# Second normalisation of a graph network's transition taken from the first's statistics, half of its rows made during the product before it

## The chip, the cores and the metric

One NeuronCore of a Trainium2 chip runs the whole program in one launch. The metric is device time in microseconds (us), the median of several executions. The core has five engines with a queue each: TensorE (PE, matrix products; PEld is its weight load), VectorE (DVE), ScalarE (ACT), GpSimd (POOL) and SyncE (SP, which starts most DMAs). They meet at semaphores.

## The reference

Four graph layers in a row on 4096 nodes with 128 features, each with a residual and a normalisation over the features. Only the transition from the first layer to the second matters here:

```python
def _layernorm(x, axis=-1, eps=1e-05):
    m = jnp.mean(x, axis=axis, keepdims=True)
    v = jnp.var(x, axis=axis, keepdims=True)
    return (x - m) / jnp.sqrt(v + eps)
...
x = _layernorm(x + _L0_gnn_ref(x, adj, adj, W1, f1, W2, f2), axis=-1)
x = _layernorm(x + _L1_gnn_ref(x, adj, ff0_w, ff1_w, attn_w, g1, b1, g2, b2), axis=-1)
...
x_norm = _ln(x, g1, b1)
...
    h = x_norm @ ff0_w[i].T
    s_src = h @ attn_w[i, :c]
    s_dst = h @ attn_w[i, c:]
    e = jax.nn.leaky_relu(s_src[:, None] + s_dst[None, :])
    e = jnp.where(mask, e, jnp.float32(NEG))
    atten = jax.nn.softmax(e, axis=1)
    att = atten @ h + x
```

The last lines are the attention layer's, for each of two heads i. So after the last of four products with the 4096 x 4096 matrix `adj`, the sum X is normalised (that is x, the residual of the attention layer), and x is normalised again with a scale g1 and a shift b1 (the layer's input V).

## The kernel before

Features are kept in 32 row tiles of 128 nodes: X and V are [128, 32, 128], and OT is the transposed form of V, [128, 4096]. Tiles are handled in eight groups of four, since four 128 x 128 transposes fill one PSUM bank of 512 words. The helper `misc` hands out banks 4 to 7 in turn; `ms_full` counts banks that TensorE has filled and `ms_free` banks that their reader has emptied. Before a bank is used again TensorE waits for its reader.

**The first layer** (`first_layer`, L740 on TensorE, L1091 on ScalarE, L1456 on VectorE) makes four products. Each runs over two halves of the columns and four uses of the four 2 MB buffers A0 to A3 a half, so 32 uses of 31 us in all, numbered u = 0 to 31. In each use, beside 64 matmuls of L756, a second job is carried along in eight chunks c = 0 to 7 (it lists each node's neighbours for the last layer). TensorE ranks a chunk (L727), ScalarE evicts it (L1006), VectorE compares it (L1426), TensorE turns it (L737), and VectorE takes its greatest entries (L1444). A third job makes weights for the third layer: VectorE cuts (L1377) and corrects (L1390, L1393), ScalarE takes Ln, Exp, Square and Exp (L1024, L1027, L1036, L1040). Each engine has one order of all this, written out by hand by the value of c. In the fourth product the results of a half are transposed and added to X by VectorE (L1484) at the end of uses 27 and 31.

**Between the layers** the helper `normalise` works in two parts. On VectorE (L1490) it takes bn_stats of 32 tiles (L1495), bn_aggr of 32 (L1498), variance plus epsilon (L1500), then waits for ScalarE's square root (L1154), then the reciprocal (L1502) and minus mean times scale (L1503), and applies them to the even groups (L1507). ScalarE applies them to the odd groups (L1158). It is called for X in place, then for V from X. TensorE waits group by group for V, transposes it (L704), and ScalarE evicts it into OT with g1 and b1 (L1172). When all eight groups are in, TensorE computes each node's scores from OT (L820, 32 products with 4 columns, two instructions each), and VectorE copies them (L1537). Then come the first source rows (L828), extremes over all nodes (L1539 to L1552) and a flag that chooses one of two branches. In the branch taken ScalarE makes tables (L1230, L1233) and rows (L1185, L1241), and TensorE starts the attention product (L871) when its last source row is done.

Of the kernel before, what the change touches and what calls it, by code (L numbers as in the profile page):

```python
# [47 lines left out]
def program(nc, x, xT, adj, adjT, W1, f1, W2, f2, ff0, ff0T, ff1T, attc, g1, b1, g2, b2,  # L48
            L2W, L2B, mu, sigma, L3W, L3b, out):
    with ExitStack() as ctx:  # L50
# [47 lines left out]
        def bank(k, n=BANK):  # L98
            return PS[:, k * BANK:k * BANK + n]
# [23 lines left out]
        cand_out = sem("cand_out")  # L123
        dv = sem("dv")
        ln_var = sem("ln_var")
        ln_std = sem("ln_std")
# [550 lines left out]
        def _(pe):  # L677
# [135 lines left out]
            last.then_inc(ms_full, 1)  # L813
            transposes(lambda t: V[:, t, :], norm=2)
            turned_from = ms.n - 8
            pe.wait_ge(sr_made, 1)
            for t in range(NT):
                if t % 4 == 0:
                    pe.wait_ge(ms_free, turned_from + t // 4 + 1)
                last = pe.matmul(bank(0)[:, 4 * t:4 * t + 4], OT[:, t * P:(t + 1) * P], RH[:, 2 * P + 1:2 * P + 5],  # L820
                                 start=True, stop=True)
            last.then_inc(d_full, 1)
            pe.wait_ge(srt_made, 1)
# [57 lines left out]
            for k in range(2):  # L881
                src = V[:, :, :] if k == 0 else OT[:, :].rearrange("p (t c) -> p t c", c=P)
                transposes(lambda t: src[:, t, :], norm=3 + k)
            drain()
# [5 lines left out]

            transposes(lambda t: X[:, t, :], norm=5)
            drain()
# [30 lines left out]

            transposes(lambda t: X[:, t, :], norm=6)
            drain()
# [64 lines left out]
        def _(act):  # L990
# [76 lines left out]
            def rows_to(v, h, scale):  # L1067
# [14 lines left out]
                act.sem_inc(v_ready, 1)  # L1082

            def first_layer(p, func, rows=None):
# [142 lines left out]
            with act.Else():  # L1227
# [7 lines left out]
                for q in range(4):  # L1235
                    for g in range(2 * q, 2 * q + 2):
                        row_tiles(g)
                    act.wait_ge(ms_free, ms.n)
                    for k in range(2):
                        w = W[:, k, q * QC:(q + 1) * QC]  # L1240
                        act.activation(w, w, ACT.Exp, scale=-0.99).then_inc(w_made, 1)  # L1241
                for q in range(4):
                    summed(q)
            OTr = OT[:, :].rearrange("p (t c) -> p t c", c=P)
            for k, rows in enumerate((V, OTr)):
                normalise(3 + k, rows, rows, k)
                turned(QT[:, k, :], cols[:, 2:3], cols[:, 3:4])
                act.sem_inc(qt_made, 1)
# [26 lines left out]
            for k in range(3):  # L1275
                guess(k, 0, 0)
            normalise(5, X, X)

# [38 lines left out]
            ms.n += 8  # L1317
            normalise(6, X, X)

# [7 lines left out]
            for h in range(2):  # L1327
# [11 lines left out]
                for e in range(3):  # L1339
                    if e == 0:  # L1340
                        act.wait_ge(rows_made, 4 * h + 4)
                    else:
# [3 lines left out]
                        .then_inc(part_a, 1)  # L1346
            normalise(7, X, X)

        @block.vector
        def _(dve):  # L1350
# [104 lines left out]
            after(did(dve.tensor_tensor(cols[:, 12:13], cols[:, 10:11], cols[:, 11:12], ALU.mult)))  # L1455
            dve.sem_inc(inv_made, 1)  # L1456
            for u in range(USES_L2):
                h, it = u // ITERS % 2, u % ITERS
                for c in range(8):
# [15 lines left out]
                    if c == 5 and u < USES_L2 - 1:  # L1475
                        mask01(u + 1, 0)
                for c in range(6, 8):
                    greatest8(u, c)
                if u >= 6 * ITERS and it == ITERS - 1:
                    dve.wait_ge(x_in, 32)  # L1480
                    for k in range(4):
                        dve.wait_ge(ms_full, 4 * h + 8 * 4 + k + 1)
                        xx = X[:, 16 * h + 4 * k:16 * h + 4 * k + 4, :]
                        dve.tensor_tensor(xx, xx, bank(4 + k).rearrange("p (t c) -> p t c", c=P), ALU.add)\  # L1484
                            .then_inc(ms_free, 1)
                if u < USES_L2 - 1:
                    s_kept(u + 1)
# [25 lines left out]
            def add_misc(n0):  # L1513
# [6 lines left out]
                dve.wait_ge(ms_free, n0 + 8)  # L1520

            dve.wait_ge(consts, 20)
            normalise(X, X)
            dve.sem_inc(x_ready, 1)


            dve.wait_ge(sr_made, 1)
# [4 lines left out]
            ins.then_inc(srt_made, 1)  # L1532
            normalise(V, X)
            dve.sem_inc(v_ready, 1)
# [58 lines left out]
            def attended(q, r):  # L1593

                dve.wait_ge(f_full, 3 * q + r + 1)
                first, n = 6 * r, min(6, 16 - 6 * r)
                at = (4 * (q % 2) + 2 * (r % 2)) * BANK
# [399 lines left out]
```

## Time and profile before

| | |
|---|---|
| median of 3 executions | 2599.84 us (2598.88 to 2600.26) |
| the profiled execution | 2597.01 us |
| its span in the trace | 2595.4 us |
| TensorE busy | 2395.7 us, 92% |
| VectorE busy | 1972.0 us, 76% |
| ScalarE busy | 989.0 us, 38% |
| mean granted TensorE clock | 0.965 |

The span is the time from the first to the last instruction of one profiled execution, and busy time is the part of it in which an engine worked. The granted clock is given as a share of full speed: 1.00 is 2.4 GHz and 0.50 is 1.2 GHz. The trace also has a chain of waits, which follows the last instruction back to what released it, and so on to the start.

### The profile page before, as it was taken

What the parts mean: (1) busy time and instruction counts of PE and PEld (TensorE: products, weight loads), DVE (VectorE), ACT (ScalarE), POOL (GpSimd) and SP (SyncE); (2) the same over time, 40 slices, a digit from 0 to 9 for tenths busy, and PEclk for the clock granted to TensorE, in tenths of its full rate; (3) what the DMA queues carried; (4) which work ended last, traced back from release to release, by engine and by line L of the source; (5) the groups of instructions that cost most, each with busy time, mean ns of one, the idle gap of its engine ahead of it and who ended that gap; (6) DMA issues with size and microseconds to landing.
All of it is one profiled execution on the core that took longest, in us unless ns stands there. A gap on an engine that the chain in (4) does not pass through costs nothing.

```text
span 2595.4 us, 23820 instructions
## 1 busy us (share of the span) xinstructions
PE 2395.7 (92%) x7889; PEld 1135.1 (44%) x7889; DVE 1972.0 (76%) x3474; ACT 989.0 (38%) x1069; POOL 306.0 (12%) x397
## 2 busy tenths in 40 slices
PE   8999999999999999589999997599979999899993
PEld 4444444444444444244444443443435444333442
DVE  5786786767676776759999997776766653899987
ACT  6575665656565454530000002878861011000001
POOL 3000000000000000000000000000000005775240
PEclk9999999999999999789999998799999999999997
DMA  9989898989899988414343432066655787544521
GB/s 363 345 308 353 304 353 311 345 314 338 327 337 345 336 322 335 180 66 157 134 162 133 159 130 114 34 243 260 274 241 227 299 315 270 140 126 136 147 64 33
DMA packets 117073, 608.65 MB, mean 235 GB/s; under 512 B 11040, under 2 KB 15936, under 8 KB 62304
## 3 DMA queue, kind: packets, MB, share of 16 engines
q1 hardware_dynamic: 92016, 513.89, 53.6%
q0 software_dynamic: 19040, 51.31, 6.3%
q10 hardware_dynamic: 5904, 42.01, 3.9%
q8 instruction: 63, 1.03, 0.2%
q14 instruction: 50, 0.41, 0.0%
HBM read 522.95 MB, written 84.21 MB: 234 GB/s over the span
## 4 chain that ended last, share of the span: by engine, by line
PE 66%; DVE 14%; ACT 11%; issue 6%; DMA 2%; POOL 1%; SPq 0%; ACTq 0%; DVEq 0%; POOLq 0%
PE PS L756 28%; PE PS L871 17%; PE PS L965 8%; PE PS L942 5%; DVE OT L1889 4%; PE PS L727 2%; PE PS L737 2%; DVE st L1495 2%; ACT R L1270 2%; DVE R L1766 2%; DVE R L1773 1%; ACT R L1292 1%; POOL V L670 1%; ACT X L1158 1%; DVE R L1434 1%
## 5 line engine op out<-in xcount | busy, mean ns | idle before, releaser
L756 PE MATMUL PS<-A,V 128*128 128x512 f32 x1024 | 490.2, 601 | 0.0
L756 PE MATMUL PS<-A,R 128*128 128x512 f32 x1024 | 489.9, 601 | 0.0
L871 PE MATMUL PS<-R 128*128 128x512 f32 x1024 | 441.1, 592 | 0.0
L942 PE MATMUL PS<-A,R 128*128 128x512 fp8e4 x1536 | 340.2, 382 | 22.4 <-DVE OT L1889 20.8
L1656 DVE SCALAR_TENSOR_TENSOR R<-R,Mt 128x1024 f32<-128x1024 f32 x256 | 322.8, 1280 | 17.9 <-PE PS L871 17.5
L1889 DVE TENSOR_TENSOR OT<-OT,PS 128x2048 f32<-128x2048 f32 x126 | 287.9, 2285 | 33.3 <-PE PS L942 31.0
L1006 ACT ACTIVATE R<-PS,cols 128x512 bf16<-128x512 f32 x256 | 173.3, 677 | 334.9 <-PE PS L727 334.7
L871 PEld LDWEIGHTS PS<-R 128*128 128x128 f32 x1024 | 193.9, 190 | 240.6 <-issue 238.2
L1426 DVE TENSOR_SCALAR R<-R 128x512 bf16<-128x512 bf16 x256 | 73.7, 290 | 280.7 <-ACT R L1006 280.3
L756 PEld LDWEIGHTS PS<-A,R 128*128 128x128 f32 x1024 | 185.3, 191 | 169.1 <-issue 165.8
L756 PEld LDWEIGHTS PS<-A,V 128*128 128x128 f32 x1024 | 185.1, 191 | 168.7 <-issue 165.4
L942 PEld LDWEIGHTS PS<-A,R 128*128 128x128 bf16 x1536 | 145.7, 98 | 216.9 <-DVE OT L1889 49.2
L1444 DVE MAX8 R<-PS 128x8 bf16<-128x128 f32 x1024 | 223.1, 281 | 0.3
L965 PE MATMUL PS<-A,V 128*128 128x512 f32 x512 | 220.2, 592 | 0.0
L1200 ACT ACTIVATE A<-PS 128x512 f32<-128x512 f32 x16 | 8.3, 602 | 439.7 <-PE PS L871 439.7
L1154 ACT ACTIVATE rstd<-rstd 128x32 f32<-128x32 f32 x7 | 1.6, 229 | 420.0 <-DVE rstd L1500 420.0
L662 POOL DMA_INDIRECT R<-table_d,R x156 | 149.5, 958 | 83.1 <-issue 45.7
L965 PEld LDWEIGHTS PS<-A,V 128*128 128x128 f32 x512 | 97.1, 190 | 121.2 <-issue 121.0
L1434 DVE TENSOR_SCALAR R<-R 128x2048 fp8e4<-128x2048 bf16 x128 | 149.8, 1211 | 0.0
L737 PEld LDWEIGHTS PS<-diagb,R 128*128 128x128 bf16 x1024 | 78.3, 98 | 152.6 <-issue 144.5
L625 POOL DMA_DIRECT2D onehot_d<-R x64 | 34.7, 542 | 934.5 <-DVE R L1434 932.2
L913 PE MATMUL PS<-A,V 128*128 128x512 f32 x256 | 113.3, 601 | 4.7 <-DMA A<-s_d 4.7
(251 smaller groups left out, 2678.6 us busy)
## 6 DMA issues: line engine op xcount, KB each, us to landing
A<-in_adjT SPq DMA_DIRECT2D x200, 2048.0 KB, 8.4
onehot_d<-R POOLq DMA_DIRECT2D x128, 256.0 KB, 7.2
A<-s_d SPq DMA_DIRECT2D x16, 2048.0 KB, 12.8
A<-onehot_d SPq DMA_DIRECT2D x32, 1024.0 KB, 6.7
s_d<-R ACTq DMA_DIRECT2D x16, 1024.0 KB, 7.6
s_d<-OT ACTq DMA_DIRECT2D x16, 1024.0 KB, 7.7
s_d<-X ACTq DMA_DIRECT2D x8, 1024.0 KB, 10.1
A<-in_adjT SPq DMA_DIRECT2D x8, 1024.0 KB
```

The lines of the kernel that those rows point to most:

```text
L662: pool.indirect_dma_start(G[:, g_at[t] + e, :], None, table_d, bass.IndirectOffsetOnAxis(ap=ORD[:, t, e:e + 1], axis=0))\
L737: last = pe.matmul(bank(6 + c % 2)[:, k * P:(k + 1) * P], Kb[:, g % 3, k * P:(k + 1) * P], diagb[:, :], start=True, stop=True)
L756: ins = pe.matmul(bank(k), v[:, blk(h, it, b ^ swapped(p)) + jj, :], A[b][:, jj * HALF + k * BANK:jj * HALF + (k + 1) * BANK], start=it == ...
L871: last = pe.matmul(agg_bank(q, k, e), Y[:, k, s, :], QA[:, n % 4, e * BANK:(e + 1) * BANK], start=s == 0, stop=s == NT - 1)
L913: ins = pe.matmul(bank(4 * h + k), V[:, (16 * h + 8 * n) % NT + j, :], rhs, start=n % ITERS == 0 and i == 0, stop=n % ITERS == ITERS - 1 a ...
L942: last = pe.matmul(bank(4 * (g % 2) + i), OP[:, e, j, :], hot[:, k, j % HOTS, i * BANK:(i + 1) * BANK], start=e == 0, stop=e == 2)
L965: ins = pe.matmul(bank(4 * h + k), V[:, blk(h, u % ITERS, b) + jj, :], A[b][:, jj * HALF + k * BANK:jj * HALF + (k + 1) * BANK], start=u % ...
L1006: act.activation(ZB[:, w, s * BANK:(s + 1) * BANK], bank(4 + c % 2), ACT.Abs, bias=cols[:, 7:8])\
L1434: dve.tensor_scalar(SB[:, w, k, :], ZB[:, w, :], HALF_SPAN + 1.5 - k, None, ALU.is_equal, saturate=False).then_inc(sb_made, 1)
L1444: last = dve.max(m8[:, w, 4 * s + k, :], bank(6 + c % 2)[:, k * P:(k + 1) * P])
L1656: dve.scalar_tensor_tensor(out=QA[:, n % 4, :], in0=W[:, k, q * QC:(q + 1) * QC], scalar=cj[:, k, s:s + 1], in1=Mt[:, s % 2, :], op0=ALU.m ...
L1889: dve.tensor_tensor(half, half, src, ALU.max).then_inc(px_free, 1)
```

## The change

- Statistics of X are taken once, in slot 0. The scale of the second normalisation comes from the same variance v: 1/sqrt(v(1 + eps) + eps^2), in slot 1. V is made straight from the unnormalised X, and `normalise` is not called for X or V here.
- The first 16 tiles (h = 0) are done inside the fourth product: statistics in use 28 on VectorE (`x_stats`, chunks 0, 2, 5, 7), aggregates in use 29 (`x_spread(0)`), square roots at the end of use 29 on ScalarE (`roots(0)`), scales in use 30 (`x_scales(0)`), and V's groups 0 to 3 on ScalarE in use 30 after chunks 2, 4, 6 and 7 (`v_rows`).
- The other 16 follow the last addition: ScalarE makes V's groups 5 and 7, VectorE groups 4 and 6.
- TensorE transposes groups 0 to 3, computes their scores, and then alternates transposes of groups 4 to 7 with scores (`turn_rows`, `scores`).
- X is normalised later, all on ScalarE: tiles 0 to 15 after OT is complete, tiles 16 to 31 after the rows and exponentials of the branch. VectorE waits for both (`x_act`) ahead of its first use of X in the attention.

```diff
@@ TensorE @@
-            transposes(lambda t: V[:, t, :], norm=2)
...
-            for t in range(NT):
-                if t % 4 == 0:
-                    pe.wait_ge(ms_free, turned_from + t // 4 + 1)
...
+            def turn_rows(g):
+
+                if g < 4:
+                    pe.wait_ge(v_act, g + 1)
+                elif g % 2 == 0:
+                    pe.wait_ge(v_dve, g // 2 - 1)
+                else:
+                    pe.wait_ge(v_act, g // 2 + 3)
+                m = misc()
+                for k in range(4):
+                    last = pe.transpose(m[:, k * P:(k + 1) * P], V[:, 4 * g + k, :], ident[:, :])
+                last.then_inc(ms_full, 1)
...
+            for g in range(4):
+                turn_rows(g)
+            for g in range(4):
+                scores(g)
+            for g in range(4, 8):
+                turn_rows(g)
+                if g > 4:
+                    scores(g - 1)
+            scores(7).then_inc(d_full, 1)
@@ ScalarE @@
+            def roots(h):
+
+                act.wait_ge(v_var, h + 1)
+                r = rstd[:, :, 16 * h:16 * h + 16]
+                act.activation(r, r, ACT.Sqrt).then_inc(v_std, 1)
+
+            def v_rows(g):
+
+                act.wait_ge(v_mean, g // 4 + 1)
+                for t in range(4 * g, 4 * g + 4):
+                    ins = act.activation(V[:, t, :], X[:, t, :], ACT.Identity, scale=rstd[:, 1, t:t + 1],
+                                         bias=st6[:, 1, t, 0:1])
+                ins.then_inc(v_act, 1)
...
+                        if u == USES_L2 - 3 and c == 7:
+                            roots(0)
+                        if u == USES_L2 - 2 and c in (2, 4, 6, 7):
+                            v_rows([2, 4, 6, 7].index(c))
...
-            normalise(1, X, X)
...
-            normalise(2, V, X)
-            turned(OT, cols[:, 0:1], cols[:, 1:2])
+            turned_half(0)
+            roots(1)
+            for g in (5, 7):
+                v_rows(g)
+            turned_half(1)
+            act.wait_ge(ms_free, ms.n)
             act.sem_inc(ot_ready, 1)
+            act.wait_ge(v_act, 6)
+            x_rows(0)
...
+                act.wait_ge(v_dve, 2)
+                x_rows(1)
                 for q in range(4):
                     summed(q)
@@ VectorE @@
+            def x_stats(g):
+
+                dve.wait_ge(ms_free, 8 * 4 + g + 1)
+                for t in range(4 * g, 4 * g + 4):
+                    did(dve.bn_stats(st6[:, 0, t, :], X[:, t, :]))
+
+            def x_spread(h):
...
+                dve.tensor_scalar(rstd[:, 1, tt], mv[:, 0, tt, 1], 1.0 + EPS, EPS * EPS, ALU.mult, ALU.add)\
+                    .then_inc(v_var, 1)
...
+                    if u == USES_L2 - 4 and c in (0, 2, 5, 7):
+                        x_stats([0, 2, 5, 7].index(c))
+                    if u == USES_L2 - 3 and c == 1:
+                        x_spread(0)
+                    if u == USES_L2 - 2 and c == 0:
+                        x_scales(0)
...
+                    if h == 1:
+                        for g in range(4, 8):
+                            x_stats(g)
+                        x_spread(1)
...
+            x_scales(1)
+            for g in (4, 6):
+                for t in range(4 * g, 4 * g + 4):
+                    ins = dve.tensor_scalar(V[:, t, :], X[:, t, :], mv[:, 0, t, 0:1], rstd[:, 1, t:t + 1],
+                                            ALU.subtract, ALU.mult)
+                ins.then_inc(v_dve, 1)
...
-            normalise(X, X)
...
-            normalise(V, X)
```

Three places of the engines' orders show it. The line numbers are those of each kernel, and what a row waits for stands in brackets. First TensorE, between the layers. Before, the last of the transposes (from V into PSUM) stand here and then the scores (from OT):

```order
L704 MATMUL PS<-ident,V 128x128 [waits ms_free,ln_act]
L704 MATMUL PS<-ident,V 128x128 x3
L704 MATMUL PS<-ident,V 128x128 [waits ms_free,ln_dve]
L704 MATMUL PS<-ident,V 128x128 x3
L704 MATMUL PS<-ident,V 128x128 [waits ms_free,ln_act]
L704 MATMUL PS<-ident,V 128x128 x3
L820 MATMUL PS<-RH,OT 128x4 [waits ms_free,sr_made]
L820 MATMUL PS<-RH,OT 128x4 x3
L820 MATMUL PS<-RH,OT 128x4 [waits ms_free]
L820 MATMUL PS<-RH,OT 128x4 x3
```

In the changed kernel, from the scores of the first groups on (L831 transposes, L843 scores):

```order
L843 MATMUL PS<-RH,OT 128x4 [waits ms_free]
L843 MATMUL PS<-RH,OT 128x4 x3
L831 MATMUL PS<-ident,V 128x128 [waits ms_free,v_dve]
L831 MATMUL PS<-ident,V 128x128 x3
L831 MATMUL PS<-ident,V 128x128 [waits ms_free,v_act]
L831 MATMUL PS<-ident,V 128x128 x3
L843 MATMUL PS<-RH,OT 128x4 [waits ms_free]
L843 MATMUL PS<-RH,OT 128x4 x3
L831 MATMUL PS<-ident,V 128x128 [waits ms_free,v_dve]
L831 MATMUL PS<-ident,V 128x128 x3
L843 MATMUL PS<-RH,OT 128x4 [waits ms_free]
L843 MATMUL PS<-RH,OT 128x4 x3
```

The score products no longer stand behind all eight transposed groups: from group 4 on, each group's scores stand behind the next group's transposes.

Second ScalarE, from the constants of the attention layer (RH and R from PSUM) to the branch, before:

```order
L1164 ACTIVATE RH<-PS 128x4 [waits ms_full,s_out1,s_out0]
L1165 ACTIVATE R<-PS 128x2x128
L1154 ACT_TABLE_LOAD
L1154 ACTIVATE rstd<-rstd 128x32 [waits ln_var]
L1158 ACTIVATE X<-X,st,rstd 128x128 [waits ln_mean]
L1158 ACTIVATE X<-X,st,rstd 128x128 x15
L1154 ACTIVATE rstd<-rstd 128x32 [waits ln_var]
L1158 ACTIVATE V<-X,st,rstd 128x128 [waits ln_mean]
L1158 ACTIVATE V<-X,st,rstd 128x128 x15
L1172 ACTIVATE OT<-PS,cols 128x512 [waits ms_full] x8
L1205 TENSOR_LOAD R [waits ms_free,flag_made]
```

and in the changed kernel:

```order
L1222 ACTIVATE RH<-PS 128x4 [waits ms_full,s_out1,s_out0]
L1223 ACTIVATE R<-PS 128x2x128
L1238 ACTIVATE OT<-PS,cols 128x512 [waits ms_full] x4
L1121 ACT_TABLE_LOAD
L1121 ACTIVATE rstd<-rstd 128x2x16 [waits v_var]
L1127 ACTIVATE V<-X,st,rstd 128x128 [waits v_mean]
L1127 ACTIVATE V<-X,st,rstd 128x128 x3
L1127 ACTIVATE V<-X,st,rstd 128x128 [waits v_mean]
L1127 ACTIVATE V<-X,st,rstd 128x128 x3
L1238 ACTIVATE OT<-PS,cols 128x512 [waits ms_full] x4
L1134 ACTIVATE X<-X,st,rstd 128x128 [waits ms_free,v_act]
L1134 ACTIVATE X<-X,st,rstd 128x128 x15
```

Four of the eight evictions into OT (L1238) have moved ahead of the square root with its table load (L1121), only two groups of V (L1127) are left here, and the rows of X (L1134) stand behind the last eviction.

Third ScalarE in use 30 of the product, in the changed kernel (L1039 evicts a chunk, L1073 is the Exp of the third job, L1127 the new rows of V):

```order
L1039 ACTIVATE R<-PS,cols 128x512 [waits y_done]
L1069 ACTIVATE R<-R,cols 128x2048 [waits s_newton]
L1039 ACTIVATE R<-PS,cols 128x512 [waits y_done]
L1073 ACTIVATE R<-R 128x2048 [waits s_square]
L1127 ACTIVATE V<-X,st,rstd 128x128 [waits v_mean]
L1127 ACTIVATE V<-X,st,rstd 128x128 x3
L1039 ACTIVATE R<-PS,cols 128x512 [waits y_done]
L1076 DMA s_d<-R 128x2048 [waits s_exp]
L1047 ACTIVATE R<-R 128x16x8 [waits m8_done]
L1127 ACTIVATE V<-X,st,rstd 128x128 [waits v_mean]
L1127 ACTIVATE V<-X,st,rstd 128x128 x3
```

The new rows stand between two evictions of chunks, so the chunk behind them is evicted later.

## Rows read from the trace of the kernel before

**Rows 1.** The page's part 4: chain of waits, share of the span by line.

```profile
PE PS L756 28%; PE PS L871 17%; PE PS L965 8%; PE PS L942 5%; DVE OT L1889 4%; PE PS L727 2%; PE PS L737 2%; DVE st L1495 2%; ACT R L1270 2%; DVE R L1766 2%; DVE R L1773 1%; ACT R L1292 1%; POOL V L670 1%; ACT X L1158 1%; DVE R L1434 1%
```

**Rows 2.** Busy by stretch: PE, PEld, DVE, ACT, POOL (count); clock, DMA share, GB/s.

```profile
940.00:1064.00 124.00, 123.71 (x411) 56.67 (x410) 85.04 (x191) 63.74 (x65) 8.12 (x15) 1.00 0.88 327
...
1077.50:1101.00 23.50, 3.37 (x16) 3.13 (x16) 18.00 (x102) 13.12 (x34) 0.00 (x0) 0.56 0.00 0
1101.00:1141.40 40.40, 32.15 (x116) 21.36 (x117) 12.99 (x28) 20.29 (x32) 0.00 (x0) 0.75 0.05 13
```

**Rows 3.** Chain of waits, in order: start us, us, engine, tile, line, count.

```profile
1067.79 6.29 DVE st L1495 x32
...
1074.11 2.23 DVE mv L1498 x32
...
1077.47 6.27 ACT X L1158 x16
...
1094.34 6.27 ACT V L1158 x16
...
1115.22 5.36 PE PS L828 x8
...
1122.64 0.47 ACTq L1205
```

**Rows 4.** Timeline, ScalarE: start us, us, line, operation, tiles, count [idle before].

```profile
1069.89 1.28 ACT L1154 ACT_TABLE_LOAD   x1
...
1100.51 5.42 ACT L1172 ACTIVATE OT<-PS,cols 128x512 f32<-128x512 f32 x8
```

**Rows 5.** Timeline, VectorE, scales and rows of V.

```profile
1093.70 0.35 DVE L1502 RECIPROCAL rstd<-rstd 128x32 f32<-128x32 f32 x1 [0.29 <-ACT rstd L1154]
1094.09 0.22 DVE L1503 SCALAR_TENSOR_TENSOR st<-mv,rstd 128x32 f32<-128x32 f32 x1
1094.20 4.19 DVE L1507 TENSOR_SCALAR V<-X,mv,rstd 128x128 f32<-128x128 f32 x16
```

**Rows 6.** Timeline, TensorE: 16 transposes at either clock.

```profile
1064.27 2.03 PE L783 MATMUL PS<-ident,OT 128*128 128x128 f32 x16 [0.56 <-ACT OT L1110]
...
1095.36 3.37 PE L704 MATMUL PS<-ident,V 128*128 128x128 f32 x16 [26.05 <-DVE V L1507]
```

**Rows 7.** Stretches of 2 us: twice the scores (L820), then the source rows (L828).

```profile
1106.00:1108.00 2.00, 2.00 (x20) 2.00 (x19) 0.00 (x0) 0.00 (x0) 0.00 (x0) 1.00 0.00 0
1112.00:1114.00 2.00, 2.00 (x11) 2.00 (x11) 0.00 (x0) 0.00 (x0) 0.00 (x0) 0.50 0.00 0
1118.00:1120.00 2.00, 2.00 (x5) 0.77 (x5) 0.00 (x0) 0.00 (x0) 0.00 (x0) 0.81 0.00 0
```

**Rows 8.** Timeline, ScalarE, use 30 of the product.

```profile
1002.89 0.69 ACT L1006 ACTIVATE R<-PS,cols 128x512 bf16<-128x512 f32 x1 [5.14 <-PE PS L727]
...
1007.24 1.28 ACT L1024 ACT_TABLE_LOAD   x1
1008.54 2.00 ACT L1024 ACTIVATE R<-R,cols 128x2048 f32<-128x2048 f32 x1
...
1014.44 0.67 ACT L1006 ACTIVATE R<-PS,cols 128x512 bf16<-128x512 f32 x1
...
1023.92 2.09 ACT L1036 ACTIVATE R<-R,cols 128x2048 f32<-128x2048 f32 x1 [1.27 <-DVE R L1393]
...
1028.29 0.67 ACT L1006 ACTIVATE R<-PS,cols 128x512 bf16<-128x512 f32 x1
```

**Rows 9.** Timeline, VectorE: use 30, and the cut of use 31.

```profile
1007.25 0.29 DVE L1426 TENSOR_SCALAR R<-R 128x512 bf16<-128x512 bf16 x1 [2.34 <-ACT R L1006]
...
1033.87 2.27 DVE L1377 SCALAR_TENSOR_TENSOR R<-A 128x2048 f32<-128x2048 f32 x1
```

**Rows 10.** Timeline, TensorE, use 30: products at full clock, the last turn.

```profile
1002.68 3.60 PE L756 MATMUL PS<-A,R 128*128 128x512 f32 x8
...
1031.90 0.39 PE L737 MATMUL PS<-diagb,R 128*128 128x128 bf16 x4
```

More of the change, by code:

```diff
@@ L124, in program @@
         dv = sem("dv")
+        v_var = sem("v_var")
+        v_std = sem("v_std")
+        v_mean = sem("v_mean")
+        v_dve = sem("v_dve")
+        v_act = sem("v_act")
+        x_act = sem("x_act")
         ln_var = sem("ln_var")
@@ L888, in _ @@
             drain()
-            transposes(lambda t: X[:, t, :], norm=5)
+            transposes(lambda t: X[:, t, :], norm=3)
             drain()
@@ L921, in _ @@
             drain()
-            transposes(lambda t: X[:, t, :], norm=6)
+            transposes(lambda t: X[:, t, :], norm=4)
             drain()
@@ L1082, in rows_to, with x_rows @@
                 act.sem_inc(v_ready, 1)
+            def roots(h):
[8 more added lines that the diff above has]
+                ins.then_inc(v_act, 1)
+            def x_rows(h):
+                for t in range(16 * h, 16 * h + 16):
+                    ins = act.activation(X[:, t, :], X[:, t, :], ACT.Identity, scale=rstd[:, 0, t:t + 1],
+                                         bias=st6[:, 0, t, 0:1])
+                ins.then_inc(x_act, 1)
             def first_layer(p, func, rows=None):
@@ L1174, in turned, with turned_half @@
                 act.wait_ge(ms_free, ms.n)
-            normalise(2, V, X)
-            turned(OT, cols[:, 0:1], cols[:, 1:2])
+            def turned_half(h):
+                for g in range(4 * h, 4 * h + 4):
+                    m = misc()
+                    act.activation(OT[:, g * BANK:(g + 1) * BANK], m, ACT.Identity, scale=cols[:, 0:1], bias=cols[:, 1:2])\
+                        .then_inc(ms_free, 1)
+            turned_half(0)
[4 more added lines that the diff above has]
+            act.wait_ge(ms_free, ms.n)
             act.sem_inc(ot_ready, 1)
+            act.wait_ge(v_act, 6)
+            x_rows(0)
             def row_tiles(g):
@@ L1317, in _ @@
             ms.n += 8
[L1318 removed]
+            normalise(4, X, X)
             for g in range(8):
@@ L1456, in _, with x_scales @@
             dve.sem_inc(inv_made, 1)
+            def x_stats(g):
[3 more added lines that the diff above has]
+            def x_spread(h):
+                after(own.n)
+                for t in range(16 * h, 16 * h + 16):
+                    last = did(dve.bn_aggr(mv[:, 0, t, :], st6[:, 0, t, :]))
+                after(last)
+                tt = slice(16 * h, 16 * h + 16)
+                did(dve.tensor_scalar(rstd[:, 0, tt], mv[:, 0, tt, 1], EPS, None, ALU.add))
+                after(own.n)
+                dve.tensor_scalar(rstd[:, 1, tt], mv[:, 0, tt, 1], 1.0 + EPS, EPS * EPS, ALU.mult, ALU.add)\
+                    .then_inc(v_var, 1)
+            def x_scales(h):
+                tt = slice(16 * h, 16 * h + 16)
+                dve.wait_ge(v_std, h + 1)
+                after(did(dve.reciprocal(rstd[:, :, tt], rstd[:, :, tt])))
+                after(did(dve.scalar_tensor_tensor(out=st6[:, 0, tt, 0], in0=mv[:, 0, tt, 0], scalar=-1.0,
+                                                   in1=rstd[:, 0, tt], op0=ALU.mult, op1=ALU.mult)))
+                dve.scalar_tensor_tensor(out=st6[:, 1, tt, 0], in0=mv[:, 0, tt, 0], scalar=-1.0,
+                                         in1=rstd[:, 1, tt], op0=ALU.mult, op1=ALU.mult).then_inc(v_mean, 1)
             for u in range(USES_L2):
@@ L1595, in attended @@
                 dve.wait_ge(f_full, 3 * q + r + 1)
+                if q == 0 and r == 0:
+                    dve.wait_ge(x_act, 2)
                 first, n = 6 * r, min(6, 16 - 6 * r)
```

29 lines of the change are left out of this document (19 added, 10 removed).

## The prediction

> **What bounds the kernel now.** I read the chain of waits by line first: the products of L756 and L871 hold 28% and 17% of the span [rows 1], so a change between the two pays only if the way from one to the other is a chain of its own. The busy times by stretch say that it is. In the product TensorE is busy for 123.71 of 124 us, with VectorE at 85.04 and ScalarE at 63.74, and from 1077.5 to 1101 us TensorE works 3.37 of 23.5 us at a mean clock of 0.56 [rows 2]. The chain in order of time then names the steps [rows 3]: statistics of X (6.29 us) and their aggregates (2.23), its rows on ScalarE (6.27), the same statistics and aggregates once more, rows of V (6.27), transposes, scores and source rows (5.36). From the last addition to X (1067.79) to the end of the scores (1115.22, where the source rows begin) there are 47.4 us in which no DMA and no large product is the limit. What follows, to the first attention product at 1141.4, isn't touched by the change.
>
> **The new chain, step by step,** from 1067.8 us in the old trace's time.
>
> VectorE: 16 statistics at 6.29/32 = 0.197 us are 3.14, 16 aggregates at 2.23/32 are 1.12, two small operations some 0.4: variances at 1072.5.
>
> TensorE goes on at once after the four constants, because groups 0 to 3 of V are there. 16 transposes at full clock took 2.03 us [rows 6], so they end near 1071.3. ScalarE has evicted the constants at 1069.89, where the load now starts [rows 4]; an eviction into OT takes 5.42/8 = 0.68 [rows 4], so groups 0 to 3 are in OT at 1072.5. Now the table load of 1.28 us [rows 4]: before it lay under VectorE's statistics, now it stands behind four evictions and is on the path. It ends at 1073.8, the root, as small as the scaling of 0.22 [rows 5], at 1074.05.
>
> VectorE: reciprocal 0.35 and two scalings of 0.22 [rows 5], with gaps: 1075.0. Then its eight tiles of V at 4.19/16 = 0.26 [rows 5]: group 4 at 1076.0, group 6 at 1077.1. ScalarE's eight tiles at 6.27/16 = 0.39 [rows 3]: group 5 at 1076.6, group 7 at 1078.1, and only then the evictions of groups 4 to 7.
>
> Meanwhile TensorE does the scores. Eight instructions make a group. With 20 in 2.00 us at clock 1.00 a group is 0.80, with 11 in 2.00 us at 0.50 it is 1.45 [rows 7]; four transposes are 0.51 and 0.84 [rows 6]. At half clock the scores of groups 0 to 3 last until 1076.6, transposes of 4 and 5 until 1078.3, the eviction of group 4 ends at 1078.8. Thereafter TensorE is the chain: scores 4, transposes 6, scores 5, transposes 7, scores 6 and 7 are 4 x 1.45 + 2 x 0.84 = 7.5, so the end is 1086.3. At full clock ScalarE paces: its evictions come back to back from 1078.1, held once by the transposes of group 7, and the scores end at 1082.9.
>
> So the scores end 28.9 us earlier at half clock and 32.3 at full. I take mostly half clock, since before it stood at 0.50 under the same score products although TensorE was busy throughout [rows 7], and one microsecond for the start, which still finds the full clock: **29.9 us**.
>
> Behind the scores, the eight instructions of the source rows took 5.36 us [rows 3], the first part of it below full clock [rows 7]; I leave that. Eight products of 512 columns at full clock took 3.60 [rows 10], so 1.8 more is the gain if the clock stays full.
>
> **Work moved under cover.** X's rows 0 to 15 on ScalarE (16 x 0.39 = 6.27 us) run from 1084 or so to 1090.5. The flag comes 7.4 us after the scores' end (as from 1115.22 to 1122.64, [rows 3]), at about 1093: covered, with 2 us to spare; if it were not, the excess is the price. X's rows 16 to 31, another 6.27, lie behind the exponentials, where ScalarE's next work is the sum of the attention's first quarter, after 64 of the 256 slots of L871, which are 17% of the span in all [rows 1], so some 110 us later. Nothing. VectorE's half of X's rows (4.2) simply goes.
>
> **Work added to the product.** In use 28 VectorE gets four times 0.79 us, in use 29 some 1.5, in use 30 some 0.9. It stands idle 2.34 us at that place in use 30 [rows 9], and in use 28 and 29 the pattern is the same: nothing. The root in use 29 with its table load (1.5 us) falls into 5.14 us of idle time of ScalarE [rows 8]: nothing. The rows in use 30 are different. Group 0 (1.57) delays the eviction of chunk 3 at 1014.44 [rows 8], and with it VectorE's slots and corrections, so that the Square at 1023.92, which waited for them, comes 1.57 later. Group 2 adds 1.57 ahead of chunk 7, which was evicted at 1028.29 [rows 8] and is now at 1031.43 to 1032.05; VectorE's comparison ends at 1032.4. TensorE wants to turn that chunk at 1031.90 [rows 10]. I take a stall of 0.5 us. Lower bound nothing; upper bound, if neither delay were absorbed in use 31, all of the inserted rows, 6.3 us. No DMA is added or moved. The load of A0 for the attention is issued behind VectorE's cut of use 31; that cut slides from 1033.87 [rows 9] to about 1038, since VectorE's slots and last greatest entries stand ahead of it, and still ends about when TensorE frees A0.
>
> **Sum.** -29.9 + 0.5 = -29.4 us. The profiled execution would go from 2597.0 to 2567.6. The median of the runs is 2.8 above the profiled one, and I forecast it: 2599.84 - 29.4 = **2570.4 us**.
>
> A rule that speaks against the change stands in the Trainium skill, "ScalarE: Activation LUTs", section "What ACT_TABLE_LOAD costs": a switch of sets is a load of 1283 ns and then a drain of about 1380 ns. The load's length agrees with the row of 1.28. By that rule the chain above would have 1.4 us more, and the sum would be -28.0.
>
> **Rivals.**
> - **A, the sum** as above, gain 27.5 to 31.5 us, 2568.3 to 2572.3. For: every step has a row. Chance 0.66.
> - **B, the clock stays full** through scores and source rows: 32.3 + 1.8 - 0.5 = 33.6, so 2566.2. For: TensorE no longer stands idle for 26 us ahead of the transposes [rows 6], and the clock was 1.00 for a stretch of the scores before [rows 7]. Against: it fell again under those very products. 0.12.
> - **C, the product pays part back.** The late chunk of use 30 makes more than one turn late, because VectorE's order is fixed and each chunk waits for the one before: up to all of ScalarE's 6.3 us and VectorE's 5.5. Gain 29.9 - 11.8 = 18.1 to 27, middle 22.6, so 2577.2. For: in the product every microsecond of TensorE is in the chain. Against: ScalarE is busy for half the time there [rows 2]. 0.13.
> - **D, a stop behind the table load.** If ScalarE stood still for the length of a load after it (bounded by the load itself, 1.28), the chain would have that more, and use 29's root would still be covered: gain 28.1, 2571.7. Against: in use 30 a load starts at 1007.24 and takes 1.28, and its activation starts at 1008.54, 0.02 later [rows 8]. 0.06. (The drain named above from the Trainium skill would be such a stop, and by its figure the gain would be 28.0; this row speaks against it.)
> - **E, slower than before: the clock at the attention's start.** The source rows ahead of L871 raise the clock (0.81 in their second half, from 0.50, [rows 7]). If the shorter, more broken work left it at 0.50, each product of L871 would take twice as long, so that a time L at half clock costs L/2. This decides from L = 59 us on; with L = 80 it is 10 us slower, 2610. Against: the 24 source instructions ahead are unchanged and TensorE has no gap after them. 0.01.
> - **F, it doesn't do what it says:** the waits on the new semaphores stand behind something late (sums of the constants, `acc_free`), so V's first half isn't used early. Then only the second pass of statistics and the rows of X leave the chain, from 1077.47 to 1094.34 in the rows of X and V [rows 3], 16.9 us: 2583. Against: the orders show the transposes directly behind the constants. 0.02.
>
> **How the numbers follow.** A change of 0.2%, 5.2 us, is about what a measurement of this kernel can tell from none. All but E lie beyond it on the fast side: faster 0.98, the same 0.01, slower 0.01. The range reaches from full clock with a little more (2565.5) to the middle of C (2577.0) and leaves out half of C, F and E, and a part of B.
>
> **What would show it.** Right: in the chain only 16 statistics behind the last addition, no TensorE gap over 1.5 us until the scores end 15 to 19 us after that addition; the table load directly ahead of the root; the first L871 some 29 us earlier; product uses 28 to 31 longer by under 1 us in all. Wrong: turns (L737) waiting for VectorE in use 30 or 31 for several microseconds; the flag's reading waiting for X's rows; a clock under 1.00 in the attention.

## The result and the profile after

The changed kernel takes 2568.47 us (median of 4, 2566.89 to 2574.12) against 2599.36 of the kernel before (median of 4, 2593.64 to 2600.26): a ratio of 0.989, 95% interval 0.9869 to 0.9911. In a second set of 5 runs against 11 the ratio was 0.9887 (0.9872 to 0.9903), 2568.93 against 2597.82. The forecast was 2570.4 in a range of 2565.5 to 2577.0. The profiled execution took 2574.12 us, the slowest of its set, with a span of 2572.5: 22.9 us less than the span before, where the medians differ by 30.9 and 28.9.

The page's part 4 of the changed kernel, the chain by line, answers to [rows 1]; L762 is the product and L904 the attention:

```profile
PE PS L762 29%; PE PS L904 17%; PE PS L998 9%; PE PS L975 5%; DVE OT L2007 4%; PE PS L743 2%; ACT R L1344 2%; DVE R L1884 2%; DVE R L1891 1%; PE PS L733 1%; ACT R L1366 1%; DVE st L1607 1%; POOL V L676 1%; DVE R L1508 1%; DVE R L1518 1%
```

The statistics between the layers have left the list's front (bn_stats is down from 2% to 1%). In the chain in order of time (start us, us, engine, tile, line, count), from TensorE's transposes of groups 0 to 3 to the last source rows, which answers to [rows 3], the last addition to X ends at 1070.30:

```profile
1071.86 3.28 PE PS L831 x16
...
1075.16 0.78 ACT OT L1238
...
1075.95 1.28 ACT L1121
...
1077.25 0.24 ACT rstd L1121
...
1077.58 0.36 DVE rstd L1553
...
1078.41 3.19 ACT V L1127 x8
1081.60 0.68 ACT OT L1238
...
1082.31 1.87 PE PS L843 x8
1084.18 0.95 PE PS L831 x4
1085.13 1.50 PE PS L843 x8
1086.63 0.95 PE PS L831 x4
1087.59 3.21 PE PS L843 x16
1090.80 6.14 PE PS L861 x8
...
1105.51 12.78 PE PS L861 x24
```

Two passes of statistics and the rows of X are gone. The chain is TensorE's transposes (L831), the fourth eviction into OT (L1238), the table load and the root (L1121), VectorE's reciprocal (L1553) and scalings, V's two groups on ScalarE (L1127), an eviction, and from 1082.31 to 1090.80 TensorE alone. The scores end 20.5 us after the last addition, against 47.5 before. The first L904 starts 47.8 us after that addition, against 73.5 before.

The stretches of 2 us in the same execution, columns as in [rows 2], show TensorE's clock (third column from the right):

```profile
1070.00:1072.00 2.00, 1.64 (x15) 1.65 (x16) 2.00 (x11) 0.03 (x1) 0.00 (x0) 1.00 0.95 393
1072.00:1074.00 2.00, 2.00 (x12) 2.00 (x11) 1.97 (x17) 1.75 (x4) 0.00 (x0) 0.50 0.98 414
1076.00:1078.00 2.00, 2.00 (x21) 2.00 (x20) 0.39 (x2) 1.46 (x2) 0.00 (x0) 1.00 0.00 0
1084.00:1086.00 2.00, 2.00 (x11) 2.00 (x12) 0.00 (x0) 0.78 (x1) 0.00 (x0) 0.50 0.00 0
1092.00:1094.00 2.00, 2.00 (x3) 0.68 (x2) 0.00 (x0) 2.00 (x7) 0.00 (x0) 0.50 0.00 0
```

It fell from 1.00 to 0.50 at 1072, with TensorE at work again after a pause of 1.50 us, and stood at 1.00 again around 1077. It was 0.50 in the later scores and in the source rows, though TensorE was busy for the whole of the stretches shown. (The 11 instructions from 1084 to 1086 are transposes and scores mixed.)

In use 30 of the product the last turn was late. VectorE's timeline, and then TensorE's (start us, us, line, operation, tiles, count, idle before):

```profile
1033.22 0.30 DVE L1500 TENSOR_SCALAR R<-R 128x512 bf16<-128x512 bf16 x1 [2.81 <-ACT R L1039]
1033.42 0.89 DVE L1518 MAX8 R<-PS 128x8 bf16<-128x128 f32 x4
```

```profile
1032.13 1.08 PE L762 MATMUL PS<-A,R 128*128 128x512 f32 x2
1034.46 0.38 PE L743 MATMUL PS<-diagb,R 128*128 128x128 bf16 x4 [1.25 <-DVE R L1518]
```

The late chunk is compared at 1033.22 to 1033.52, as the forecast has it, shifted by the 1.14 us by which this execution was late already (use 27's addition ends at 940.66, against 939.51 before). But the turn also waits until VectorE has taken the greatest entries of chunk 5 (L1518) from the PSUM bank that both chunks use, and these stand behind the comparison on VectorE: TensorE starts at 1034.46, after 1.25 us of idle time.

### The profile page after: what moved, and what is told of

The parts are those of the page before. It is cut to its first block, busy times and chain, and to the rows that moved or that the text cites. A ratio compares the mean times of both kernels' runs of the same rounds, so it can differ in the third digit from the quotient of the medians.

```text
span 2572.5 us, 23698 instructions
## 1 busy us (share of the span) xinstructions
PE 2394.8 (93%) x7824; PEld 1138.0 (44%) x7889; DVE 1957.8 (76%) x3390; ACT 1000.0 (39%) x1094; POOL 305.3 (12%) x397
## 3 DMA queue, kind: packets, MB, share of 16 engines
q10 hardware_dynamic: 5904, 42.01, 4.0%
## 4 chain that ended last, share of the span: by engine, by line
PE 66%; DVE 13%; ACT 11%; issue 6%; DMA 2%; POOL 1%; ACTq 0%; SPq 0%; DVEq 0%; POOLq 0%
PE PS L762 29%; PE PS L904 17%; PE PS L998 9%; PE PS L975 5%; DVE OT L2007 4%; PE PS L743 2%; ACT R L1344 2%; DVE R L1884 2%; DVE R L1891 1%; PE PS L733 1%; ACT R L1366 1%; DVE st L1607 1%; POOL V L676 1%; DVE R L1508 1%; DVE R L1518 1%
## 5 line engine op out<-in xcount | busy, mean ns | idle before, releaser
L762 PE MATMUL PS<-A,V 128*128 128x512 f32 x1024 | 490.4, 602 | 1.7
L762 PE MATMUL PS<-A,R 128*128 128x512 f32 x1024 | 490.0, 601 | 1.8 <-issue 0.2
L904 PE MATMUL PS<-R 128*128 128x512 f32 x1024 | 441.1, 592 | 0.0
L904 PEld LDWEIGHTS PS<-R 128*128 128x128 f32 x1024 | 194.3, 190 | 240.2 <-issue 237.8
L1039 ACT ACTIVATE R<-PS,cols 128x512 bf16<-128x512 f32 x256 | 173.2, 677 | 327.1 <-PE PS L733 278.6
L762 PEld LDWEIGHTS PS<-A,R 128*128 128x128 f32 x1024 | 185.6, 191 | 168.9 <-issue 165.6
L762 PEld LDWEIGHTS PS<-A,V 128*128 128x128 f32 x1024 | 185.5, 191 | 168.5 <-issue 165.2
L1518 DVE MAX8 R<-PS 128x8 bf16<-128x128 f32 x1024 | 223.6, 284 | 0.1
```

The costliest lines, as they stand in the source:

```text
L762: ins = pe.matmul(bank(k), v[:, blk(h, it, b ^ swapped(p)) + jj, :], A[b][:, jj * HALF + k * BANK:jj * HALF + (k + 1) * BANK], start=it == ...
L904: last = pe.matmul(agg_bank(q, k, e), Y[:, k, s, :], QA[:, n % 4, e * BANK:(e + 1) * BANK], start=s == 0, stop=s == NT - 1)
L1039: act.activation(ZB[:, w, s * BANK:(s + 1) * BANK], bank(4 + c % 2), ACT.Abs, bias=cols[:, 7:8])\
L1518: last = dve.max(m8[:, w, 4 * s + k, :], bank(6 + c % 2)[:, k * P:(k + 1) * P])
```

## The experiments

Each kernel is the changed one with one edit, unless said. Three stretches are read from each trace: "uses 28 to 31", from the end of VectorE's addition to X at the end of use 27 to the end of the one at the end of use 31; "scores", from the end of that last addition to the end of the score products; "attention", from the same end to the start of the first attention product. Each is a sum or difference of start and duration in the timelines. e1 to e4, e5 to e8 and e9 to e11 were three sets with the kernel before in each, and its three medians lie within 0.2 us, so e1_again serves as the changed kernel for all.

| kernel | uses 28 to 31, us | scores, us | attention, us | time, median (lowest to highest), us | ratio to before, 95% |
|---|---|---|---|---|---|
| before | 128.24 | 47.47 | 73.51 | 2597.82, 2597.97, 2597.86 in the three sets | |
| changed | 129.64 | 20.49 | 47.82 | 2568.47 (2566.89 to 2574.12) | 0.9869 to 0.9911 |
| e1_again | 129.64 | 19.73 | 46.54 | 2568.93 (2568.51 to 2574.08) | 0.9872 to 0.9903 |
| e2_all_in_tail | 128.24 | 32.93 | 58.50 | 2584.13 (2580.98 to 2584.82) | 0.9929 to 0.9954 |
| e3_rows_3457 | 128.24 | 19.73 | 47.20 | 2567.97 (2564.66 to 2568.61) | 0.9859 to 0.9892 |
| e4_table_early | 129.64 | 18.31 | 45.08 | 2568.14 (2567.37 to 2569.30) | 0.9863 to 0.9895 |
| e5_extremes_first | 129.65 | 19.72 | 42.01 | 2565.83 (2562.59 to 2565.89) | 0.9854 to 0.9883 |
| e6_scores_last | 129.64 | 23.06 | 50.24 | 2573.84 (2572.42 to 2578.11) | 0.9891 to 0.9920 |
| e7_x_ahead | 129.65 | 26.33 | 53.01 | 2578.00 (2574.95 to 2583.74) | 0.9909 to 0.9934 |
| e8_x_late | 129.65 | 19.72 | 46.78 | 2571.09 (2569.67 to 2577.43) | 0.9884 to 0.9916 |
| e9_all_three | 128.24 | 18.31 | 41.16 | 2561.66 (2560.59 to 2565.55) | 0.9846 to 0.9878 |
| e10_wide_scores | 129.64 | 16.22 | 41.30 | 2567.70 (2566.57 to 2569.46) | 0.9871 to 0.9904 |
| e11_all_wide | 128.24 | 15.75 | 38.11 | 2560.23 (2559.31 to 2566.20) | 0.9847 to 0.9884 |

The theory behind them: the gain is a shorter chain between the last addition and the attention, in three parts (one pass of statistics and rows less, half of the rest done early, scores between transposes), and it is bounded by ScalarE's queue in the middle and by TensorE at half clock at the end. The rival: most of it is only the second pass that fell away, and the early half is given back in the product.

**e1_again**, no edit.

> The changed kernel once more, unaltered, to see how far its time and its clock scatter. Theory: about 2568 us (gain 29 to 32), with another profile in which use 30 again stalls 1.3 to 1.5 us at the last turn, and the stretch from the last addition to the first attention product is 44 to 48 us, by whether TensorE's clock is full during the transposes and scores. Rival (the profiled run at 2574 was typical and the other runs lucky): 2572 to 2575 us.

The time is 2568.93, and the stall in use 30 is there to 0.01 us. The stretches repeat to 0.01 us ahead of the last addition, while behind it they differ with the clock: here it was still 1.00 until about 7 us after the addition, the first 16 transposes took 1.94 us in place of 3.40, and the attention started 1.28 us sooner. The rival (2574 is typical) fell, though one of the five runs took 2574.08 again.

**e2_all_in_tail**: nothing is done during the product.

```diff
-                    if u == USES_L2 - 4 and c in (0, 2, 5, 7):
-                        x_stats([0, 2, 5, 7].index(c))
...
-                        for g in range(4, 8):
+                        for g in range(8):
                             x_stats(g)
+                        x_spread(0)
                         x_spread(1)
...
-            turned_half(0)
+            roots(0)
             roots(1)
-            for g in (5, 7):
+            for g in (1, 3, 5, 7):
                 v_rows(g)
+            turned_half(0)
             turned_half(1)
```

> V still comes straight from the sum and ahead of X, and scores still interleave, but no statistics, scales or rows are done during the product: all 32 tiles follow the last addition. Theory (the half done early shortens the chain by 3.1 us of statistics, 1.1 of aggregates, 3.1 of rows on ScalarE, and by scores that run under the other work): 9 to 11 us slower than the changed kernel, 2577 to 2580, and use 30 without its 1.4 us stall. Rival (nearly all of the gain is the second pass and the rows of X; the early half is given back in the product and in scores at half clock): within 4 us of the changed kernel.

Its chain, in order of time as above, with the last addition's end at 1067.02:

```profile
1067.02 6.21 DVE st L1528 x32
...
1077.06 6.26 ACT V L1122 x16
...
1084.13 5.52 PE PS L838 x32
...
1096.75 3.21 PE PS L838 x16
1099.95 5.01 PE PS L856 x8
...
1125.68 0.43 PE PS L899
```

Statistics of 32 tiles and V's 16 tiles on ScalarE are back in the chain. The attention starts 58.50 us after the addition, 12.0 more than in e1_again, and uses 28 to 31 take 1.40 less: 10.6 us net, as the theory has it. The medians are 15.2 us apart, and 2584.13 lies above the expected 2577 to 2580: more than the traces explain. The rival fell: taking one pass away, moving X and mixing scores with transposes give 73.51 - 58.50 = 15.0 us of the chain, the early half 12.0.

**e3_rows_3457**: the early rows after other chunks.

```diff
-                        if u == USES_L2 - 2 and c in (2, 4, 6, 7):
-                            v_rows([2, 4, 6, 7].index(c))
+                        if u == USES_L2 - 2 and c in (3, 4, 5, 7):
+                            v_rows([3, 4, 5, 7].index(c))
```

> The four groups of V made in use 30 stand after chunks 3, 4, 5 and 7 in place of 2, 4, 6 and 7. Theory (the stall of the last turn comes from the group ahead of chunk 3's eviction and the one ahead of chunk 7's): no wait of the last turn in use 30, 1.2 to 1.5 us faster than the changed kernel. Rival (any 6 us more on ScalarE in one use delays the turn by the same chain): the stall stays, time the same.

Uses 28 to 31 are back at 128.24, exactly as before the change, and no turn waits in use 30. Two groups were moved at once, so which of them mattered isn't shown. All of the product's cost was this one turn, and the statistics, aggregates, root and scales put into uses 28 to 30 cost nothing. In the times the 1.4 us can't be resolved (2567.97 against 2568.93).

**e4_table_early**: a root that nothing uses, where ScalarE waits.

```diff
             keep_cand(USES_L2 - 1, 1)
+            act.activation(cols[:, 15:16], cols[:, 5:6], ACT.Sqrt)
             for w in range(2):
```

> A square root of one constant column (its result is used by nothing) stands behind the last candidate copy of the product, so that the table load of the root falls into ScalarE's wait for TensorE's constants. Theory (the load of 1.28 us is on the chain behind the four evictions): scales of the second half come 1.3 us earlier and the attention starts 0.9 to 1.3 us earlier. Rival (VectorE's aggregates set the root's time, or TensorE's scores at half clock swallow it): scales 0 to 0.5 us earlier, the attention's start the same.

ScalarE's timeline, with the last addition's end at 1068.56:

```profile
1066.61 1.28 ACT L1206 ACT_TABLE_LOAD   x1
...
1070.65 2.78 ACT L1239 ACTIVATE OT<-PS,cols 128x512 f32<-128x512 f32 x4
1073.32 0.23 ACT L1121 ACTIVATE rstd<-rstd 128x32 f32<-128x32 f32 x1
1074.48 3.19 ACT L1127 ACTIVATE V<-X,st,rstd 128x128 f32<-128x128 f32 x8 [0.94 <-DVE st L1557]
```

The load lies at 1066.61, under TensorE's constants, and the root follows the evictions directly. V's rows start 5.92 us after the addition, against 7.35 in e1_again, and the scores end 1.42 earlier, the attention starts 1.46 earlier. So the load was on the chain with its full length, and its gain reached the last scores. In the times it is within the scatter.

**e5_extremes_first**: the source rows behind the extremes.

```diff
-            for g in range(2):
-                source_rows(g)
             pe.wait_ge(ext_made, 1)
...
-            for g in range(2, 8):
+            for g in range(8):
                 source_rows(g)
```

> TensorE does the two small products for the extremes directly behind the scores, and all source rows after them. Theory (the eight instructions of source rows, 5.2 to 6.1 us, stand between the scores and the flag, and ScalarE's reading of the flag and its tables, 5 us, can run beside them): flag 5 to 6 us earlier, attention's start 4 to 5.5 us earlier, 2563 to 2565 us. Rival (source rows are needed as soon as the flag is, so that they only change place): the flag is earlier, the attention's start by under 1.5 us.

TensorE's timeline (L843 scores, L866 and L868 extremes, L861 source rows, L902 attention):

```profile
1082.40 3.41 PE L843 MATMUL PS<-RH,OT 128*128 128x4 f32 x16
1086.97 0.37 PE L866 MATMUL PS<-ident,R 128*4 128x128 f32 x1 [1.15 <-DVE R L1655]
...
1088.48 6.68 PE L861 MATMUL PS<-OT,SRt 128*128 128x512 f32 x8
1095.88 3.70 PE L861 MATMUL PS<-OT,SRt 128*128 128x512 f32 x8 [0.73 <-ACT R L1253]
...
1108.10 2.31 PE L902 MATMUL PS<-R 128*128 128x512 f32 x5
```

The first eight source instructions now run at 1088.48 beside ScalarE's reading of the flag, and the rest come at ScalarE's pace. The attention starts 4.5 us sooner. The edit is not part of the change, but shows that 4.5 us of the source rows' 5.9 stood in the chain without need.

**e6_scores_last**: all transposes, then all scores.

```diff
-            for g in range(4):
-                turn_rows(g)
-            for g in range(4):
-                scores(g)
-            for g in range(4, 8):
-                turn_rows(g)
-                if g > 4:
-                    scores(g - 1)
+            for g in range(8):
+                turn_rows(g)
+            for g in range(7):
+                scores(g)
```

> TensorE transposes all eight groups first and then does all 64 score instructions, as in the kernel before. Theory (at half clock TensorE is the chain behind group 4, so scores done early shorten it): the scores end 4 to 5.5 us later after the last addition than in the changed kernel. Rival (ScalarE paces, scores fill gaps that cost nothing): within 1 us.

TensorE's timeline, with the last addition's end at 1067.69:

```profile
1076.74 3.40 PE L831 MATMUL PS<-ident,V 128*128 128x128 f32 x16 [4.32 <-DVE V L1633]
1079.98 10.77 PE L843 MATMUL PS<-RH,OT 128*128 128x4 f32 x64
```

The scores end 3.3 us later than in e1_again, less than the 4 to 5.5 expected. The granted clock stood at 1.00 for part of these scores (21 instructions in the 2 us from 1080), where in e1_again it was 0.50 for all of the last four groups; how much of the difference that makes was not measured. The attention starts 3.7 later, and the time is 4.9 higher. Interleaving is worth about 3.5 us of the 27.

**e7_x_ahead**: 16 tiles of X ahead of the evictions.

```diff
+            act.wait_ge(v_act, 4)
+            x_rows(0)
             turned_half(0)
...
-            act.wait_ge(v_act, 6)
-            x_rows(0)
```

> ScalarE normalises X's tiles 0 to 15 ahead of the first four evictions instead of behind the last: 6.3 us more in its queue. Theory (ScalarE is on the chain through evictions, table load, root and V's rows): the scores end 5.5 to 6.5 us later. Rival (TensorE at half clock is the chain and ScalarE has slack): 1 to 3 us later.

It is 6.60 us more until the scores' end, 6.5 until the attention, for 6.25 us of work put in. ScalarE's queue is the chain there, without slack. The time is 9.1 us higher, with a wide spread of the runs.

**e8_x_late**: the same tiles behind the exponentials.

```diff
-            act.wait_ge(v_act, 6)
-            x_rows(0)
...
+                act.wait_ge(v_act, 6)
+                x_rows(0)
                 act.wait_ge(v_dve, 2)
                 x_rows(1)
```

> X's tiles 0 to 15 follow the exponentials together with 16 to 31. Theory (they are covered where they stand, and there too): attention's start the same within 0.3 us, time within 1 us. Rival (they hold back ScalarE's reading of the flag or its instruction stream): 1 to 3 us faster.

The attention starts after 46.78 us, against 46.54: the rows of X are covered in both places. The median is 2.2 us above e1_again's, outside the 1 us that was expected, but with overlapping intervals. The two profiled executions are 1.3 us apart, and that much lies already ahead of use 28 (938.24 against 936.91 at the end of use 27's addition), which the edit doesn't touch.

**e9_all_three**: the edits of e3, e4 and e5 together.

> The edits of e3, e4 and e5 together. Theory (they lie on one chain and add up): uses 28 to 31 take 128.2 us, the attention starts 40.5 to 41.5 us after the last addition, 7 us less in all than the changed kernel, 2560 to 2563 us. Rival (earlier scales only lengthen TensorE's and ScalarE's other waits): the attention's start at 42 or later, time as e5.

As the sum has it: 128.24 for the uses, 41.16 to the attention, 6.8 us less than e1_again in the two together, and 7.3 in the time.

**e10_wide_scores**: score products 128 columns wide.

```diff
-            act.activation(RH[:, 2 * P + 1:2 * P + 5], m[:, 2 * P:2 * P + 4], ACT.Copy).then_inc(sr_made, 1)
+            act.activation(RH[:, 0:4], m[:, 2 * P:2 * P + 4], ACT.Copy).then_inc(sr_made, 1)
...
-                    last = pe.matmul(bank(0)[:, 4 * t:4 * t + 4], OT[:, t * P:(t + 1) * P], RH[:, 2 * P + 1:2 * P + 5],
+                    last = pe.matmul(bank(0)[:, 4 * t:4 * t + 128], OT[:, t * P:(t + 1) * P], RH[:, 0:128],
...
-                ins = dve.tensor_scalar(SRt[:, k, :], SRt[:, k, :], RH[:, 2 * P + 1 + 2 * k:2 * P + 2 + 2 * k],
+                ins = dve.tensor_scalar(SRt[:, k, :], SRt[:, k, :], RH[:, 2 * k:2 * k + 1],
```

> The changed kernel with score products of 128 columns instead of 4 (124 of them are leftovers of the loaded weights, overwritten by the next product; columns past the last are never read). Theory (TensorE's clock falls to 0.50 although it is busy, because these products stream few columns): the granted clock is 1.00 for most of the scores, a group takes 0.8 to 1.0 us instead of 1.6, the eight source instructions 3.6 to 4.5 us instead of 5.8 to 6.1, and the attention starts 4 to 7 us earlier. Rival (the clock falls because of the pauses between the pieces, or because transposes count as idle too): the clock is as before, and wider products cost 0 to 1.5 us.

Three stretches of 2 us in its trace (early scores, last scores, source rows), and TensorE's timeline of the last two groups of scores and of the source rows:

```profile
1073.84:1075.84 2.00, 2.00 (x21) 2.00 (x20) 0.66 (x7) 1.98 (x3) 0.00 (x0) 1.00 0.10 41
1083.84:1085.84 2.00, 2.00 (x18) 1.83 (x17) 0.00 (x0) 1.66 (x4) 0.00 (x0) 1.00 0.00 0
1085.84:1087.84 2.00, 2.00 (x7) 1.01 (x7) 0.90 (x4) 2.00 (x7) 0.00 (x0) 1.00 0.00 0
```

```profile
1083.87 2.19 PE L843 MATMUL PS<-RH,OT 128*128 128x128 f32 x16
1085.89 3.60 PE L861 MATMUL PS<-OT,SRt 128*128 128x512 f32 x8
```

The clock is 1.00 in all of them. Two groups of scores take 2.19 us, against 3.41 in e1_again at the same place, and the source rows 3.60, against 5.92. The attention starts 5.2 us sooner than in e1_again. The rival, that the pauses between the pieces lower the clock, fell: TensorE paused here for 1.45 us ahead of group 4's transposes and 1.55 ahead of its scores, in e1_again for 1.56 and 0.90. With the wider products the clock stayed at 1.00 to the end of these source rows. A group still took 1.06 to 1.16 us, a little more than the 0.8 to 1.0 expected. In the medians only 1.2 us of the 5.2 can be seen; the profiled execution had lost 3.3 us against e1_again's ahead of use 28 (940.20 against 936.91).

**e11_all_wide**: e9 and e10 together.

> e9 with the wide score products of e10. Theory: 3 to 6 us faster than e9, 2555 to 2559 us. Rival (wide products do nothing for the clock): as e9 or up to 1.5 us slower.

It takes 2560.23 us, with 38.11 us to the attention, the shortest of all, 3.05 less than e9. The last two groups of scores take 2.19 us here too, where the nine other traces that mix scores with transposes have 3.41. The median is above the expected 2555 to 2559: it is only 1.4 us below e9's and the intervals overlap, so that the times alone don't put it ahead of e9. Both beat the kernel before and, by 7 to 9 us in the medians, the changed one.

## Why the prediction was right

**The sum, against the traces.** Forecast were 28.9 us less until the scores' end at half clock, and 29.9 with a microsecond for the clock; measured 27.0 in the profiled execution and 27.7 in e1_again. The steps came as written until V's rows: scales ready 7.35 us after the addition in e1_again (7.25 forecast), group 4 evicted at 11.2 (11.0). The profiled execution was 0.8 later because its transposes ran at half clock, where I had full. The rest is the term of TensorE's last stretch: 4 groups of scores and 2 of transposes took 8.5 us (1082.31 to 1090.80), not 7.5. I had taken a group of scores from a count of 11 instructions in 2 us, 1.45, and four transposes at 0.84; in the chain after, groups took 1.50 to 1.87, and four transposes 0.95. The microsecond for the clock did not come either: it was given to the scores of groups 0 to 3, which end before V's group 4 is there and so don't matter.

**Behind the scores** I had left 5.36 us for the source rows. They ran at half clock nearly to their end: 6.14 in the profiled execution and 5.78 in e1_again. To the attention it was 25.7 us less in the profiled execution and 27.0 in e1_again.

**The product.** I forecast a stall of 0.5 us at the last turn of use 30 by the comparison's end. It was 1.40. The step missed the turn's other wait: the greatest entries of chunk 5, 0.89 us of VectorE behind that comparison. The rest, which I had put at nothing, cost nothing (e3). Rival C fell: one turn was late, not several.

**Work moved.** ScalarE's timeline of the changed kernel, the rows of X and the next instruction behind the flag:

```profile
1088.52 6.26 ACT L1134 ACTIVATE X<-X,st,rstd 128x128 f32<-128x128 f32 x16
1102.46 1.28 ACT L1302 ACT_TABLE_LOAD   x1 [7.68 <-issue]
```

They end at 1094.78, and in the chain the flag's reading begins at 1098.99: 4.2 us to spare, where I had 2. e8 moved them and found nothing, e7 put them where they are not covered and paid all of them.

**Table load.** It stood on the chain with 1.28 us, and e4 gave 1.4 back. The drain that the Trainium skill adds in "ScalarE: Activation LUTs", section "What ACT_TABLE_LOAD costs", isn't in the traces: the load ends at 1077.23 and the root starts at 1077.25. Rival D fell.

**Rival B** was wrong for this kernel, but e10 shows what a full clock is worth: 5.2 us, as the prediction's own terms have it (3.4 for the scores and 1.8 for the source rows). It came with wider products, which the change doesn't have. Rivals E and F fell: the clock was 1.00 in the attention, and the transposes began behind the constants.

**The whole.** The traces give 1.4 - 25.7 = -24.3 us and 1.4 - 27.0 = -25.6, less than the 29.4 forecast; the medians give -30.9 and -28.9, about as much. So the forecast met the medians with terms that were 4 to 5 us too large together: the mechanism is shown, but that the number fits so well is partly luck. By the traces the gain lies below rival A's 27.5 to 31.5 us, and taken from the 2599.84 of the forecast it would give 2574.2 to 2575.5, still inside the stated range but not where it was expected. Of the prediction's own signs of being right, the load stood directly ahead of the root, and no pause of TensorE in the changed kernel was over 1.5 us (one in e1_again was 1.56). But the scores ended 20.5 and 19.7 us after the addition, not 15 to 19, and uses 28 to 31 grew by 1.40 us, not by under 1.

The difference is of the size of the scatter. Between executions the end of use 27's addition, ahead of all that the change touches, varied from 936.2 to 940.7 us over the 13 traces; the trace before (939.5) and e1_again (936.9) differ there by 2.6. The 28.1 us between these two spans add up: 2.6 ahead of use 28, 25.6 in the changed stretch, and 0.1 less behind the attention's start (1454.1 us to the end before, 1454.2 in e1_again). Most of the 2.6 is there early: ScalarE's evictions into OT at the end of half of an earlier product start at 413.24 us in the trace before, 414.26 in the changed kernel's and 410.13 in e1_again's. And the mean granted clock of the kernel before was 0.960 in its slowest run (2604.47 us) and 0.966 in a fast one (2595.12), with 0.965 in the profiled one. What makes the start vary was not tried. Whether low clock costs the kernel before more than its one trace shows, which could explain the rest, stays open.

## What to carry over

Two normalisations in a row need one pass of statistics, and what comes behind may start from the raw sum. When a chain passes between engines, work done early shortens it only by what stood on that chain. For work put into a busy stretch, read all the waits of each instruction behind it: here the turn's second wait came last, and the forecast had only the first. Where TensorE is in the chain, look at the granted clock in that stretch as well as at its busy share.

## What the runs showed of the hardware

In the kernel before, TensorE's clock fell from 1.00 to 0.50 while the engine was busy without a pause, under products of 4 columns. Its timeline and two stretches behind that of 1106 to 1108, which stood at 1.00 [rows 7]:

```profile
1104.67 10.55 PE L820 MATMUL PS<-RH,OT 128*128 128x4 f32 x64
```

```profile
1108.00:1110.00 2.00, 2.00 (x14) 2.00 (x13) 0.00 (x0) 0.00 (x0) 0.00 (x0) 0.63 0.00 0
1110.00:1112.00 2.00, 2.00 (x11) 2.00 (x11) 0.00 (x0) 0.00 (x0) 0.00 (x0) 0.50 0.00 0
```

In the changed kernel it stayed at 0.50 through the last four groups of scores, and it stayed at 1.00 there under the same number of products of 128 columns that do the same work (e10), with pauses of the same size around them. At full clock the wide ones cost next to nothing: the first 32 instructions took 3.74 us, against 3.63 in e1_again. A load of ScalarE's table can be put where the engine waits, by a function call on one column whose result nobody reads: in e4 the 1.28 us of the load left the chain and the attention started 1.46 us earlier.
